# Evacuations, row halves and copies reordered in a two-layer cross-attention kernel

**Profiler page.** One profiled execution on the slowest core, in us unless ns is written; L12 is line 12 of the kernel. 1 busy time (PEld: TensorE's weight loads), 2 busy tenths in 40 slices (PEclk: granted clock), 3 DMA queues, 4 the chain that ended last, 5 costly groups with the idle time before them and its releaser, 6 DMA issues.

```text
span 1435.2 us, 31553 instructions
## 1 busy us (share of the span) xinstructions
PE 1369.2 (95%) x12865; PEld 876.1 (61%) x12865; DVE 885.3 (62%) x1583; ACT 685.3 (48%) x1322; POOL 438.7 (31%) x488
## 2 busy tenths in 40 slices
PE   6999999999998789999999999999999999999997
PEld 4556666666665555544556666666666666666665
DVE  6778888978876868444345545455545445545565
ACT  3557766667745745221234444434444434444432
POOL 3125666666665721200001211111211111211123
PEclk9999999999999889999999999999999999999999
DMA  8226444445352054133432333322242412333421
GB/s 264 68 65 175 128 126 100 123 124 155 88 158 76 17 193 147 38 117 115 112 72 53 101 72 105 72 82 54 59 113 63 113 41 54 100 73 92 101 69 40
DMA packets 117533, 140.56 MB, mean 98 GB/s; under 512 B 49789, under 2 KB 91789, under 8 KB 115341
## 3 DMA queue, kind: packets, MB, share of 16 engines
q1 hardware_dynamic: 116201, 136.28, 35.1%
q10 hardware_dynamic: 1188, 2.27, 0.5%
HBM read 63.15 MB, written 21.35 MB: 59 GB/s over the span
## 4 chain that ended last, share of the span: by engine, by line
PE 48%; DVE 3%; issue 1%; ACT 1%; POOL 0%; POOLq 0%; ACTq 0%; DVEq 0%
PE attn_p_proj L985 17%; PE attn_p_proj L980 14%; PE attn_p_max L1008 3%; PE attn_p_sc L1225 2%; PE attn_p_sc L1039 2%; PE attn_p_sc L1038 2%; PE attn_p_pv L1067 1%; PE attn_p_proj L1147 1%; PE attn_p_pv L1066 1%; PE attn_p_pv L1068 1%; DVE attn_nmax L1609 1%; PE attn_p_max L1147 1%; DVE attn_knat L1642 1%; ACT attn_probs L1373 1%; ACT attn_knat L1402 0%
## 5 line engine op out<-in xcount | busy, mean ns | idle before, releaser
L1609 DVE TENSOR_REDUCE attn_nmax<-attn_p_max 100x1 f32<-100x722 f32 x250 | 225.8, 903 | 114.8 <-PE attn_p_max L1008 112.1
L691 POOL TENSOR_TENSOR attn_probs<-kernel_w_first,attn_probs 128x400 f16<-128x400 f32 x96 | 90.6, 943 | 671.5 <-ACT attn_probs L1373 671.5
L985 PE MATMUL attn_p_proj<-kv_w_v,attn_ctxT 128*128 128x512 f16 (+1 forms) x1152 | 264.3, 379 | 0.0
L1363 ACT ACTIVATE kernel_w_first<-attn_p_sc,attn_score_bias 128x400 f32<-128x400 f32 x192 | 113.5, 591 | 307.9 <-PE attn_p_sc L1039 307.9
L980 PE MATMUL attn_p_proj<-attn_ctxT,kv_w_k 128*128 128x361 f16 x1536 | 249.1, 317 | 4.1 <-DVE attn_knat L1642 3.5
L691 POOL TENSOR_TENSOR attn_probs<-attn_p,attn_probs 128x400 f16<-128x400 f32 x182 | 191.6, 1057 | 152.8 <-ACT attn_probs L1373 147.2
L980 PEld LDWEIGHTS attn_p_proj<-attn_ctxT,kv_w_k 128*128 128x128 f16 x1536 | 144.6, 97 | 88.6 <-DVE attn_knat L1642 9.7
L985 PEld LDWEIGHTS attn_p_proj<-kv_w_v,attn_ctxT 128*128 128x128 f16 (+1 forms) x1152 | 110.4, 101 | 111.0
L1363 ACT ACTIVATE attn_p<-attn_p_sc 128x400 f32<-128x400 f32 x192 | 96.2, 501 | 133.9 <-PE attn_p_sc L1035 129.6
L985 PE MATMUL attn_p_proj<-l_w_v,attn_ctxT 128*128 128x512 f16 (+1 forms) x576 | 132.2, 379 | 1.5 <-DVE attn_vbuf L1648 1.4
L980 PE MATMUL attn_p_proj<-attn_ctxT,kernel_w_first 128*128 128x361 f16 x768 | 128.0, 317 | 0.0
(11 more groups left out here) (284 smaller groups left out, 2599.1 us busy)
## 6 DMA issues: line engine op xcount, KB each, us to landing
kv_w<-attn_knat SPq DMA_DIRECT2D x128, 180.5 KB, 3.4
attn_kstack<-attn_knat SPq DMA_DIRECT2D x192, 90.2 KB, 2.2
ctx_turned<-attn_ctxT SPq DMA_DIRECT2D x8, 1444.0 KB, 8.4
attn_ctxT<-ctx_turned SPq DMA_DIRECT2D x8, 1444.0 KB, 8.4
attn_kstack_b<-attn_knat SPq DMA_DIRECT2D x64, 180.5 KB, 3.6
attn_c<-in_ctx_dram SPq DMA_DIRECT2D x35, 256.0 KB, 3.1
kv_w_v<-in_L_xattn_w_dram SPq DMA_DIRECT2D x7, 1024.0 KB, 5.8
q_parts<-attn_probs SPq DMA_DIRECT2D x16, 200.0 KB, 2.5
```

Of the source, the lines that this page charges most:

```text
L691: eng.tensor_tensor(probs[:r, g % 2, 1, t, :HG * SQ], p32[:r, t % 3, :], probs[:r, g % 2, 0, t, :HG * SQ], ALU.subtract).then_inc(p_lo_mad ...
L985: last = pe.matmul(bank[:r, :], ctxT[:, cpar, ca, k, P * t:P * t + r], w_v[:, wa, k, c0:c0 + E], **flags)
L1363: act.activation(p32[:r, t % 3, :], p_sc[:r, t % 2, :HG * SQ], ACT.Exp, bias=bias_col[:r, 0:1] if score_bias else 0.0).then_inc(exp_made, 1)
L1609: dve.tensor_reduce(nmax[:SQ, hh:hh + 1], max_banks(u, g, hh)[:SQ, :, :HALF], AX.XY, ALU.max, negate=True).then_inc(max_made, 1)
```

**Timings so far.**

- median of 3 runs: 1438.63 us (1438.37 to 1440.14)
- the profiled execution: 1436.97 us, span 1435.2 us
- TensorE busy: 1369.2 us, 95% of the span
- VectorE busy: 885.3 us, 62%
- ScalarE busy: 685.3 us, 48%
- GpSimd busy: 438.7 us, 31%
- TensorE busy from 620 to 1430 us (layer 1): 794.8 of 810 us

**Task.**

```python
# layer 0: 16 heads of 32
qn, kn, vn = (layer_norm(t, ln1_g, ln1_b) for t in (x, ctx, ctx))
Q, K, V = heads(qn @ wq + bq), heads(kn @ wk + bk), heads(vn @ wv + bv)
attn = softmax(Q @ K.T / sqrt(32))
x = x + (attn @ V) @ wo + bo
x = x + gelu(layer_norm(x, ln2_g, ln2_b) @ w1 + b1) @ w2 + b2
# layer 1: 16 heads of 64
q, k, v = heads(x @ Wq), heads(ctx @ Wk), heads(ctx @ Wv)
w = softmax(q / sqrt(64) @ k.T - 0.5 * 2.0**2 / (0.5 * 4.0)**2)
out = layer_norm((w @ v) @ Wfc + x) * gamma + beta
```

**Modification.** ScalarE evacuates V, in every slot of layer 0, ahead of the exponential of the same step, and in layer 1 the first evacuation of steps 1 to 3 likewise. In slot `U - 1` of layer 0 ScalarE does the high half and the copy of the row tiles ahead of the exponential, and VectorE their low half at the head of the step of the high half; VectorE takes two V evacuations to the head of their steps there. In layer 1 the transpose of the last group's maxima goes behind the products with V and the projection. One copy of the PV result and two jobs of GpSimd get other places.

```diff
--- before.py
+++ after.py
@@ -396,6 +396,7 @@
         self.last_bias_t = 17
         self.last_row = {2: 1, 3: 1, 4: 2, 5: 3, 6: 3, 7: 6, 8: 7, 10: 12, 11: 13}
         self.row_place = [4, 9, 13, 17, 18]
+        self.evac_first = (16, 22)
         self.row_acc, self.row_sum, self.row_stat, self.row_pow, self.row_centre = 0, 2, 3, 4, 5
         self.row_final, self.row_hi, self.row_lo, self.row_turn, self.row_copy = 6, 7, 8, 10, 11
         self.shared_lo = {(last, g, t) for g in (1, 2, 3) for t in (1, 3, 5)} | {(last, 3, 4)} if layer == 0 else set()
@@ -1177,7 +1178,8 @@
                         max_scores(s, par, 0, t)
                     if has_scores and not scores_first:
                         scores(s, s - 1, 1 - par, g, t)
-                    if layer == 1 and s > 0:
+                    turn_behind = layer == 1 and (s == 0 or j == KT * (NG - 1) + MAX_T)
+                    if layer == 1 and not turn_behind:
                         turns(s, kind, j)
                     if 0 <= t - PV_T < HG:
                         if layer == 0 and s == U + 1:
@@ -1194,7 +1196,7 @@
                     if proj:
                         for a in sl.proj[j]:
                             project(s, par, cpar, a)
-                    if layer == 1 and s == 0:
+                    if turn_behind:
                         turns(s, kind, j)
                     if sl.row_tile(s, j, sl.row_turn) is not None:
                         row_turn(s, sl.row_tile(s, j, sl.row_turn))
@@ -1447,6 +1449,13 @@
                 prep, proj, has_scores, outs = kind
                 for j in range(sl.n):
                     g, t = divmod(j, KT)
+                    early = sl.evac[j][:1] if proj and (layer == 1 and 1 <= j < KT - 2 or layer == 0 and j > 2 * KT) else []
+                    for a in early:
+                        evacuate(s, par, a)
+                    if layer == 0 and s == U - 1 and sl.row_tile(s, j, sl.row_hi) is not None:
+                        row_hi(sl.row_tile(s, j, sl.row_hi))
+                    if layer == 0 and s == U - 1 and sl.row_tile(s, j, sl.row_copy) is not None:
+                        row_copy(sl.row_tile(s, j, sl.row_copy))
                     if has_scores:
                         exp(s - 1, g, t)
                         if j > 0:
@@ -1474,12 +1483,12 @@
                         if i == 1:
                             act.wait_ge(proj_ready, NPROJ * (U - 2) + 8)
                         act.activation(next_weights[i][1][:, k], next_w32[i][:, k], ACT.Identity, scale=WS).then_inc(next_hi_made, 1)
-                    if sl.row_tile(s, j, sl.row_copy) is not None:
+                    if s != U - 1 and sl.row_tile(s, j, sl.row_copy) is not None:
                         row_copy(sl.row_tile(s, j, sl.row_copy))
-                    if sl.row_tile(s, j, sl.row_hi) is not None:
+                    if s != U - 1 and sl.row_tile(s, j, sl.row_hi) is not None:
                         row_hi(sl.row_tile(s, j, sl.row_hi))
                     if proj:
-                        for a in sl.evac[j]:
+                        for a in sl.evac[j][len(early):]:
                             evacuate(s, par, a)
                 if has_scores:
                     prob_hi(s - 1, NG - 1, KT - 1)
@@ -1776,6 +1785,11 @@
                         nxt = (s - 1, g + 1) if has_scores else None
                     else:
                         nxt = (s, 0) if proj else None
+                    early = sl.evac[j][:1] if layer == 0 and s == U - 1 and j in sl.evac_first else []
+                    for a in early:
+                        evacuate(s, par, a)
+                    if layer == 0 and s == U - 1 and sl.row_tile(s, j, sl.row_hi) is not None:
+                        row_lo(sl.row_tile(s, j, sl.row_hi))
                     if nxt and t < HG:
                         take_max(*nxt, t)
                         if t == HG - 1:
@@ -1820,7 +1834,7 @@
                     if t == PV_T + HG - 1:
                         if g == 0 and outs:
                             copy_pv(s - 2, NG - 1)
-                        if g > 0 and has_scores:
+                        if g > 0 and has_scores and (layer, s, g) != (0, U, NG - 1):
                             copy_pv(s - 1, g - 1)
                     if layer == 0 and (s, j) in sl.next_lo:
                         i, k = sl.next_lo[s, j]
@@ -1840,7 +1854,9 @@
                         row_centre(sl.row_tile(s, j, sl.row_centre))
                     if sl.row_tile(s, j, sl.row_final) is not None:
                         row_final(sl.row_tile(s, j, sl.row_final))
-                    if sl.row_tile(s, j, sl.row_lo) is not None:
+                        if (s, sl.row_tile(s, j, sl.row_final)) == (U, EARLY - 1):
+                            copy_pv(s - 1, NG - 2)
+                    if sl.row_tile(s, j, sl.row_lo) is not None and s != U - 1:
                         row_lo(sl.row_tile(s, j, sl.row_lo))
                     if sl.row_tile(s, j, sl.row_stat) not in (None, EARLY - 1):
                         row_stat(sl.row_tile(s, j, sl.row_stat))
@@ -2056,6 +2072,8 @@
                 prep, proj, has_scores, outs = kind
                 for j in range(sl.n):
                     g, t = divmod(j, KT)
+                    if layer == 0 and outs and j == sl.out_lo_t - 1 and s != U + 1:
+                        out_lo(s)
                     if has_scores and j > 0 and (layer == 0 or (t - 1) % 2 == 0) and (s - 1, *divmod(j - 1, KT)) not in sl.shared_lo:
                         prob_lo(pool, s - 1, *divmod(j - 1, KT))
                     if layer == 0 and prep and j == sl.var_t:
@@ -2065,14 +2083,14 @@
                             normalise(s - 2, NG - 2 + g)
                         if g >= 2 and has_scores and (s, g) != (U, NG - 1):
                             normalise(s - 1, g - 2)
-                    if layer == 0 and s == U and j == KT * (NG - 1):
+                    if layer == 0 and s == U and j == KT * (NG - 1) + MAX_T - 1:
                         normalise(s - 1, 1)
                     if layer == 1 and t == PV_T + HG - 1:
                         if g == 0 and outs:
                             normalise(s - 2, NG - 1)
                         if g > 0 and has_scores:
                             normalise(s - 1, g - 1)
-                    if outs and j == sl.out_lo_t and not (layer == 0 and s == U + 1):
+                    if layer == 1 and outs and j == sl.out_lo_t:
                         out_lo(s)
                     if sl.row_tile(s, j, sl.row_pow) is not None:
                         row_power_of(sl.row_tile(s, j, sl.row_pow))
```

**Estimate beforehand.** The prediction took TensorE, with its short waits, to bound both attention stages. Its terms summed to minus 13 us, 3.5 given back left minus 9.5 of 1438.6, so 1429 us, range 1421 to 1437.

**After the run.** The edit saved 1.8% of the run time.

The kernel with the change takes 1413.04 us (median of 4 runs, 1411.22 to 1413.48) against 1438.5 us before (4 runs). The ratio is 0.9819, 95% interval 0.9802 to 0.9836. So 25.5 us are gone, outside the range that was forecast. The profiled execution took 1413.48 us, its span is 1411.7 us, 23.5 us less than the span before.

A forecast was written before the change was run, and what follows sets the result against it.

The forecast's parts named there:

- What bounds the kernel: Both attention stages: TensorE sets the time, busy for nearly all of them, and can lose only the sum of its short waits.
- The transpose behind the products with V, 4.5 us: Layer 1, last group's maxima: the transpose finds the shared bank free, removing 14 waits of 4.6 us in all: minus 4.5.
- K ahead of the exponential, 2 us: Layer 1, three steps: evacuating K first takes on part of 17 waits worth 3.5 us: minus 2.
- A third of the waits for the maxima in layer 0, 2.5 us: Layer 0: ScalarE's V first lets VectorE reach its maxima sooner; a third of TensorE's 8.5 us of waits counted: minus 2.5.
- The slot with the row work, 3.5 us: Layer 0, slot with row work: waits for row copy, V, row sum and low half shrink; 3.5 of 5.4 us counted.
- 0.5 for the last copy and GpSimd: The last copy of the PV result and the GpSimd moves add about nothing certain: minus 0.5.
- That the next engine in line takes over: Layer 0, slot with row work: the reason for counting only 3.5 of the 5.4 us of waits.
- That GpSimd's move adds nothing certain: GpSimd moves: counted with the last PV copy as about nothing certain, minus 0.5 together.
- 3.5 us given back by later exponentials: Waits uncovered behind the removed ones, above all exponentials now 0.7 us later, give back 3.5 us.
- The rival outcome of 1443 us: Layer 0: six V evacuations per slot delay exponentials, 0.3 us for each of 48, losing 14 us; chance of slower 0.05.

**Why the prediction missed the size of the gain.**

The forecast was 1429 us, 9.5 us less than before, range 1421 to 1437; measured were 1413.0 us, 25.5 less. The direction and the places were right, the sizes were not. The main cause of the outcome is that TensorE bounds both attention stages, so that nearly every removed wait is time. Half of the gain is the removal of two short stops in each unit of layer 1 (673.5 to 660.5 us). Next is V taken out of PSUM (evacuated) ahead of the exponential in layer 0: with that alone slots 2 to 6 were 7.0 us shorter and the kernel 9.3 us faster.

Three steps of the sum failed. It took a wait's idle time for its whole cost, where each stop cost 0.16 us more. It counted a third of TensorE's waits for the maxima in layer 0, where those of slots 1 to 6 fell from 6.7 to 1.4 us. And it gave back 3.5 us to later exponentials, which gave back nothing that could be found.

- **What bounds the kernel.** TensorE, with its short waits as the only slack: right. Each of the 12 middle units of layer 1 fell from 43.03 to 42.18 us, and that is the sum of the two stops to 0.01 us.
- **The transpose behind the products with V, 4.5 us.** Mechanism right, size too small. Alone it made the kernel 7.4 us faster and a unit 0.48 us shorter. The forecast took the idle time of 0.32 us for the whole cost of a stop. Two successive starts stood 0.48 us further apart than without it. With 0.16 us for each of the 14, the 4.6 us of idle time become 6.8; layer 1 of that kernel was 6.9 us shorter.
- **K ahead of the exponential, 2 us.** Too small twice over: idle time was counted instead of lost starts, and of 3.5 us of idle time only a part was credited. Alone it made the kernel 6.5 us faster (by the trace of layer 1, 6.0 us): the 3.2 us of idle time that went and 0.16 for each of its 16 waits make 5.8.
- **A third of the waits for the maxima in layer 0, 2.5 us.** The largest miss of one term. With V first alone slots 2 to 6 lost 7.0 us (5.1 of idle, 1.9 of busy time), and TensorE's waits for maxima in slots 1 to 6 fell from 6.7 to 1.4 us. VectorE had waited 13.1 us in 24 waits for ScalarE's half of V before it could get to the next maximum. That row stood in the trace before and was not put beside the waits for the maxima; it pointed to one common cause, and the kernel with V first alone bears it out. A second cause overlaps with it: in slots 2 to 6 GpSimd's low half of the output held up one of VectorE's operations by 1.5 to 1.9 us, and moving that job alone gained 4.2 of the same 7.0 us.
- **The slot with the row work, 3.5 us, and 0.5 for the last copy and GpSimd.** The stretch lost 5.5 us. The row jobs alone made the kernel about 3.3 us faster. Of the 5.5 us TensorE's idle time is 4.0 (24.6 to 20.6) and its busy time 1.5, the latter with about as many stops as before and a granted clock of 0.90 against 0.86 from 440 to 540 us; what share is the clock's is open. The wait for the row copy went from 1.6 us to nothing and that for the row sum from 2.3 to 1.2 us. That for V, 1.4 us, was already 0.2 with V first alone. That the next engine in line takes over came true in part: TensorE's waits for the maxima rose there from 1.5 to 2.6 us. Its waits for their halves read 4.1 us against 1.0 before, but they read 2.8 and 3.8 in the two kernels that changed layer 1 alone, so that rise is not shown to come from the change. That GpSimd's move adds nothing certain was right for the total. Alone it gave 1.3 us (ratio 0.9982 to 1.0), because it gained 4.2 us in slots 2 to 6 and the stretch behind them was 2.3 us longer.
- **3.5 us given back by later exponentials.** This step failed outright. With K first alone each unit of layer 1 was shorter by exactly the stop removed (0.37 us), and with V first TensorE showed no wait for an exponential in slots 1 to 6 of layer 0, as before the change. The sign was in the trace before: from slot 3 to slot 6 ScalarE had stood idle 61.7 us ahead of its exponentials, waiting for scores. That is 1.1 us on average for each of 56 waits, room for 0.7 us of work in front; after the change 31.5 us of that were left, and 25.2 us more were waits for the projections that it now takes first.
- **The rival outcome of 1443 us,** 14 us lost to exponentials that come 0.3 us late in 48 places, did not occur, for the same reason.

How the parts add up: alone they gave 7.4 (transpose), 6.5 (K), 9.3 (V), 3.3 (row jobs) and 1.3 us (GpSimd), 27.8 in all against 25.5 measured. V and GpSimd's move overlap: together they gave only 7.2 us by their ratio, and with that figure the sum is 24.4. Each part is known to about 1 to 2.5 us, so that the sum comes within 1 us of 25.5 is partly luck. The traces are closer: 6.9 and 6.0 us of layer 1 make its 12.9, slots 2 to 6 gave 7.0 with V first alone as in the full change, and the stretch with the row work gave 5.5. That is 25.4 us, and the time ahead of slot 1, longer by 1.9 us for no reason found in the change, leaves the 23.5 of the spans. Of the 9.3 us of V alone, 2.0 lie in the row stretch, where TensorE's idle time did not fall (24.6 and 24.9 us).

ScalarE's idle time ahead of the exponentials, before and then after, from slot 3 to slot 6 of layer 0 (who waited for whom, us, times, longest):

```profile
ACT attn_p L1363 <- PE attn_p_sc L1035: 61.7, 56, 2.2
```

```profile
ACT attn_p L1365 <- PE attn_p_sc L1036: 31.5, 40, 1.3
ACT attn_vbuf L1413 <- PE attn_p_proj L986: 25.2, 18, 2.1
```

The page "Perfetto Trace Analysis" of the Trainium skill (section "Tensor Engine Instruction (MATMUL, LD_WEIGHTS)") says that TensorE's end times are estimated from an instruction's size and not observed. By that rule idle time on TensorE is a difference to a modelled end, and starts are the firmer measure. The traces agree: both kinds of stop in layer 1 cost 0.16 us more than their idle time. With the same matmuls TensorE's busy time fell by 5.2 us in layer 1, where some 30 stops went (4.8 us at 0.16), and by 1.8 us in slots 2 to 6. The 1.5 us of the row stretch don't come from fewer stops, and elsewhere the busy time rose by 1.3, which leaves the 7.2.

**What to carry to other kernels.**

On a TensorE that bounds its stage, price a wait by how far apart the starts on both sides of it stand, less their usual distance; the idle time in a row was too low, here by 0.16 us a wait, which is half as much again for a wait of 0.3 us. Before charging a delay to a job that moves back, look at what that engine waits for ahead of it: ScalarE waited 61.7 us for scores in four slots, so its exponential had room. And move one engine's job only with the other's in view: GpSimd's move alone gained 4.2 us in slots 2 to 6, and behind them it made TensorE's waits for the maxima 4.5 us instead of 1.5. Last, read a stretch that the change left alone in several kernels before crediting a difference: the row stretch read 297.6 and 298.5 us with the same work.

**What the runs showed of the hardware.**

VectorE's subtraction of two tensors in SBUF (128x512, fp32 and fp16) takes 0.68 us alone and 2.2 to 2.5 us where GpSimd runs two such operations back to back. The kernel before, slot 3, VectorE:

```profile
228.23 2.54 DVE L1581 TENSOR_TENSOR attn_cparts<-attn_c,attn_cparts 128x512 f16<-128x512 f32 x1
```

and GpSimd:

```profile
226.51 1.70 POOL L691 TENSOR_TENSOR attn_probs<-attn_p,attn_probs 82x400 f16<-82x400 f32 x1 [0.65 <-ACT attn_probs L1373]
228.18 1.15 POOL L2053 TENSOR_TENSOR attn_oparts<-attn_o,attn_oparts 100x512 f16<-100x512 f32 x1
229.29 0.94 POOL L691 TENSOR_TENSOR attn_probs<-attn_p,attn_probs 128x400 f16<-128x400 f32 x1
```

VectorE's operation began 0.05 us after GpSimd's and ended 0.54 us after GpSimd's second one. With GpSimd's job one step earlier it took

```profile
228.99 0.68 DVE L1581 TENSOR_TENSOR attn_cparts<-attn_c,attn_cparts 128x512 f16<-128x512 f32 x1
```

The page "SBUF — State Buffer" of the Trainium skill (section "SBUF: two separate sides") states the rule: a VectorE operation with two SBUF inputs and a GpSimd operation that reads SBUF need the same port pair, the first to start holds it for its whole instruction, and the other blocks. The trace agrees, and adds that VectorE did not get the pair between two operations of GpSimd that followed each other directly. In the middle slots the end of this blocking was worth 0.8 to 1.0 us a slot, and nothing once V came first; made anew beside the row work, the blocking raised TensorE's waits for the maxima there by 3.0 us, and by 2.7 us with V first.
